# Order of work at the seams of a fused attention and mixture-of-experts kernel

### What is the reference?

```python
x = x + ln(attn(ln(x)))            # x: 2 x 4096 x 256
x = x + ln(ffn(ln(x)))

# attn: groups of 64 tokens, QK = 64, H = 512
qk = silu(x @ Wqk.T + bqk); v = silu(x @ Wv.T + bv)
quad_q, lin_q, quad_k, lin_k = rope(qk[..., None, :] * gamma + beta)
quad_out = relu(quad_q @ quad_k.T / 64 + bias) ** 2 @ v       # inside each group
lin_out  = lin_q @ (lin_k.T @ v / n)                          # over the whole sequence
out = ln((silu(x @ Wg.T + bg) * (quad_out + lin_out)) @ Wo.T + bo)

# ffn: 32 experts, 4 of them per token out of the best 4 of 8 groups, capacity 1280
scores = softmax(x @ wg.T); w, idx = top4(scores)
dest = expert * 1280 + running position of the token in its expert
out = sum over the 4 experts of w * (silu(xe @ w1) * (xe @ w3)) @ w2
out += (silu(x @ sw1) * (x @ sw3)) @ sw2                      # shared expert, all tokens
```

### What does the change do?

It alters the order of items in the lists of the engines, and one bank: the logits of `step_both` are written to bank 6 and not to bank 2 beside the counts. In pass b the first gate of the next block is computed ahead of the output projection. The queries of block 8 go ahead of the second half of its neighbour's projection, and the values of block 8 are computed at the end of pass b. The statistics of x for blocks 9 and 10 move behind the gated products. The load and the split of the shared expert's weights move from block 14 to block 9. In `step_both` and `step_tail` the third and first layer norm's statistics go ahead of the second's, the square roots wait for the last of them, and in the tail these parts are spread behind the shared pieces. GpSimd's scatters are the same, in other portions.

```diff
--- before.py
+++ after.py
@@ -246,6 +246,7 @@
         SET = {"eps": 2, "bmat": 9, "q": 12, "vb": 19, "v": 22, "gb": 23}
 
         LAG = 4
+        ALL_SC, HALF_SC = TB * TOPK, TB * TOPK // 2
         TAIL = (6, 6, 6, 14)
 
         def attention(eng, name, first_a, step_a, last_a, first_b, step_b, step_both, step_tail, last_b):
@@ -388,6 +389,10 @@
                 if m < NB - 1:
                     sp.wait_ge(p_lo, g * KH)
                     load_v(g + 1)
+                if g == NB + 1:
+                    load_w((sw1, sw3, sw2))
+                    for n in range(GC):
+                        load_c(n)
                 if g == NB - 4:
                     load_x(xa, NB, ld_x)
                 if on[3]:
@@ -395,11 +400,6 @@
                 if on[2]:
                     store_x2(g - 2)
                     load_x(xb, g - 1, ld_xb)
-                if g == NBLK - 2:
-                    sp.wait_ge(p_lo, (NB + 1) * KH)
-                    load_w((sw1, sw3, sw2))
-                    for n in range(GC):
-                        load_c(n)
                 if g == NB - 3:
                     next_x(NB + 1)
                 if g == NB - 2:
@@ -485,12 +485,12 @@
 
         @block.gpsimd
         def _(pool):
-            def scatter(g, half):
-
-                q, HJ = g % NRB, TB * TOPK // 2
-                if half == 0:
+            def scatter(g, first, last):
+
+                q = g % NRB
+                if first == 0:
                     pool.wait_ge(d_rec, g + 1)
-                for j in range(half * HJ, (half + 1) * HJ):
+                for j in range(first, last):
                     pool.indirect_dma_start(
                         xe_d, bass.IndirectOffsetOnAxis(ap=dsti[q][:, j:j + 1], axis=0), rowb[q][:, j // TOPK, :], None,
                         bounds_check=NSLOT - 1, oob_is_err=False).then_inc(st_row[q], 16)
@@ -532,7 +532,7 @@
                 if m < NB - 1:
                     heads(g + 1)
                 if g >= NB:
-                    scatter(3 + m // 2, m % 2)
+                    scatter(3 + m // 2, m % 2 * HALF_SC, (m % 2 + 1) * HALF_SC)
 
             def last_a(b):
                 pass
@@ -557,21 +557,23 @@
                 if g == NB - 2:
                     normalise(NB + 1)
                 if g == NB - 1:
-                    scatter(NB - 6, 1)
-                if on[4] and g != NB - 1:
-                    scatter(g - 4, 0)
-                if on[4] and g != NB - 1 and g != NB - 2:
-                    scatter(g - 4, 1)
+                    scatter(NB - 6, HALF_SC, ALL_SC)
+                if g == NB - 2:
+                    scatter(g - 4, 0, HALF_SC)
+                elif on[4] and g != NB - 1:
+                    scatter(g - 4, 0, ALL_SC)
                 if g == NB:
-                    scatter(NB - 1, 0)
-                    scatter(NB - 1, 1)
+                    scatter(NB - 1, 0, ALL_SC)
 
             def step_both(g, m, on):
                 normalise(g + 2)
                 heads(g + 1)
-                scatter(3 + m // 2, m % 2)
                 if on[1]:
+                    scatter(3, 0, 6)
                     weigh_rows(g - 1)
+                    scatter(3, 6, HALF_SC)
+                else:
+                    scatter(3 + m // 2, m % 2 * HALF_SC, (m % 2 + 1) * HALF_SC)
 
             def step_tail(g, m, on, sh):
                 if on[1]:
@@ -771,9 +772,11 @@
                                                bias=nm[:, first + t:first + t + 1], scale=rs[:, first + t:first + t + 1])
                 ins.then_inc(done, 1)
 
-            def roots(g, on):
-
-                if on[1]:
+            def roots(g, on, weighed_last=False):
+
+                if weighed_last and on[2]:
+                    act.wait_ge(d_st2, g - 1)
+                elif on[1]:
                     act.wait_ge(d_st1, g)
                 elif on[3]:
                     act.wait_ge(d_st3, g - 2)
@@ -857,26 +860,30 @@
                 if on[3]:
                     norm_3(g - 3)
                 if g == NB - 1:
-                    silu_u(NB, 0)
+                    silu_u(NB, 2)
                 if on[2]:
                     norm_2(g - 2, on[3])
                 if on[1]:
                     norm_1(g - 1, on[2])
                 out_rows(g, on[1])
-                if g == NBLK - 2:
+                if g == NB - 1:
+                    for t in range(TB):
+                        values(NB, t)
+                if g == NB + 1:
                     split_w(0, 0)
 
             def step_both(g, m, on):
                 x_out(g + 1, 5)
                 turn(g - 4, 0)
                 if on[3]:
-                    roots(g, on)
+                    roots(g, on, True)
                     scales(0, g)
                     norm_3(g - 3)
                 query_high(g, m)
                 silu_u(g + 1, 5)
-                for t in range(TB):
-                    values(g, t)
+                if m > 0:
+                    for t in range(TB):
+                        values(g, t)
                 expo(g - 4)
                 sqrt_x(g + 3)
                 if on[2]:
@@ -885,21 +892,23 @@
                     norm_1(g - 1, on[2])
 
             def step_tail(g, m, on, sh):
+                shared(sh[0])
+                turn(g - 4, 6)
+                shared(sh[1])
                 if on[3]:
-                    roots(g, on)
-                shared(sh[0])
+                    roots(g, on, True)
+                shared(sh[2])
                 if on[3]:
                     scales(1, g)
                     norm_3(g - 3)
-                turn(g - 4, 6)
-                shared(sh[1])
+                shared(sh[3])
                 if on[2]:
                     norm_2(g - 2, on[3])
-                shared(sh[2])
+                expo(g - 4)
+                shared(sh[4])
                 if on[1]:
                     norm_1(g - 1, on[2])
-                expo(g - 4)
-                for n in sh[3:]:
+                for n in sh[5:]:
                     shared(n)
                 if m == NB + 2:
                     split_w(1, 1)
@@ -1312,10 +1321,6 @@
                 gated(g, 1, on[1])
                 if on[2]:
                     add_bias(g - 2)
-                if g == NB - 2:
-                    x_stats(NB + 1)
-                if g == NB - 1:
-                    x_stats(NB + 2)
                 gated(g, 2, on[1])
                 if on[4]:
                     less_max(g - 4, routing, 6, 0)
@@ -1324,6 +1329,10 @@
                 gated(g, 3, on[1])
                 if g == NBLK - 1:
                     e_low(0, 0, 0)
+                if g == NB - 2:
+                    x_stats(NB + 1)
+                if g == NB - 1:
+                    x_stats(NB + 2)
                 if on[3]:
                     stats_3(g - 3)
                 if on[1]:
@@ -1349,25 +1358,25 @@
                     rotate(NB)
                 if on[4]:
                     slots(g - 4, 7, 0)
-                if g == NBLK - 2:
+                if g == NB + 1:
                     split_w(0, 0)
 
             def step_both(g, m, on):
                 routing = Own(dve, o_rt, (g - 4) * 10)
-                if on[2]:
-                    add_bias(g - 2)
-                    stats_2(g - 2)
                 if on[3]:
                     stats_3(g - 3)
                 if on[1]:
                     stats_1(g - 1)
+                if on[2]:
+                    add_bias(g - 2)
+                    stats_2(g - 2)
                 if m > 0:
                     slots(g - 5, 2, TB * E)
                 if on[3]:
                     scales(0, g)
                 q_and_k(g)
                 q_low(g)
-                less_max(g - 4, routing, 2, 0)
+                less_max(g - 4, routing, 6, 0)
                 groups(g - 4, routing)
                 x_stats(g + 3)
                 rotate(g + 1)
@@ -1380,26 +1389,26 @@
 
             def step_tail(g, m, on, sh):
                 routing = Own(dve, o_rt, (g - 4) * 10)
-                if on[2]:
-                    add_bias(g - 2)
-                    stats_2(g - 2)
+                shared(sh[0])
                 if on[3]:
                     stats_3(g - 3)
                 if on[1]:
                     stats_1(g - 1)
-                shared(sh[0])
+                shared(sh[1])
+                if on[2]:
+                    add_bias(g - 2)
+                    stats_2(g - 2)
+                shared(sh[2])
                 if on[3]:
                     scales(1, g)
-                shared(sh[1])
                 less_max(g - 4, routing, 6, 0)
                 groups(g - 4, routing)
-                shared(sh[2])
+                shared(sh[3])
                 experts(routing)
+                shared(sh[4])
                 weights(g - 4)
                 if on[2]:
                     add_x(g - 2, on[3])
-                shared(sh[3])
-                shared(sh[4])
                 slots(g - 4, 7, 0)
                 if g - 4 == NBLK - 1:
                     empties()
```

(26 more changed lines are left out.)

### What did one profiled run look like?

The page is one execution under the profiler, slowest core; times in us unless marked ns, Lnnn a source line. Parts: engine busy times, 40 slices in busy tenths (PEclk is TensorE's granted clock), DMA queues, the critical chain, the costliest instruction groups (busy, mean ns, idle before and its releaser), DMA issues.

```text
span 1780.9 us, 30317 instructions
## 1 busy us (share of the span) xinstructions
PE 1601.2 (90%) x11005; PEld 1390.0 (78%) x11005; DVE 997.1 (56%) x3034; ACT 915.3 (51%) x1692; POOL 965.7 (54%) x730
## 2 busy tenths in 40 slices
PE   4999999877999998688998999999999999999920
PEld 4565776665556776578998999999999999999920
DVE  5453147778751468656644555555555555555547
ACT  2342355554432465565544555555555555555545
POOL 2431014866885127544353777777667677776630
PEclk8999999978999999799999999999999999999965
DMA  4233334535446245354345676776877766766567
GB/s 157 95 131 121 121 113 159 202 125 178 166 167 214 95 155 195 118 163 154 122 169 170 164 164 144 176 170 145 191 171 184 168 149 160 164 156 150 117 160 247
DMA packets 176372, 279.14 MB, mean 157 GB/s; under 512 B 38459, under 2 KB 123879, under 8 KB 170589
## 3 DMA queue, kind: packets, MB, share of 16 engines
q1 hardware_dynamic: 107088, 193.91, 33.2%
q0 software_dynamic: 63168, 73.94, 19.8%
q10 hardware_dynamic: 5968, 9.34, 2.0%
HBM read 144.47 MB, written 186.52 MB: 186 GB/s over the span
## 4 chain that ended last, share of the span: by engine, by line
PE 77%; DVE 10%; ACT 7%; DMA 2%; POOL 2%; issue 2%; ACTq 0%; POOLq 0%; SPq 0%; DVEq 0%
PE bank L1493 14%; PE bank L1491 14%; PE bank L1492 14%; PE bank L1546 6%; PE bank L1654 5%; PE bank L1586 5%; PE bank L1704 4%; PE bank L1523 3%; PE bank L1672 3%; ACT yt L953 2%; DVE st L963 2%; PE bank L1512 1%; PE bank L1691 1%; DVE x2r L1445 1%; DMA xa<-in_x 1%
## 5 line engine op out<-in xcount | busy, mean ns | idle before, releaser
L622 POOL DMA_INDIRECT y_d<-eo,sx x320 | 501.6, 1567 | 239.0 <-ACT eo L923 125.4
L1491 PE MATMUL bank<-eh,wh 128*128 128x256 f32 x1536 | 452.7, 295 | 0.0
L1493 PE MATMUL bank<-eh,wl 128*128 128x256 f32 x1536 | 437.0, 284 | 0.0
L1492 PE MATMUL bank<-el,wh 128*128 128x256 f32 x1536 | 436.8, 284 | 0.0
L494 POOL DMA_INDIRECT xe_d<-row,dsti x256 | 268.2, 1048 | 137.6 <-issue 73.3
L1492 PEld LDWEIGHTS bank<-el,wh 128*128 128x128 f32 x1536 | 297.3, 194 | 0.0
L1491 PEld LDWEIGHTS bank<-eh,wh 128*128 128x128 f32 x1536 | 297.1, 193 | 0.0
L1493 PEld LDWEIGHTS bank<-eh,wl 128*128 128x128 f32 x1536 | 296.4, 193 | 0.0
L1142 DVE TENSOR_TENSOR hf<-bank,sa 128x512 f32<-128x512 f32 x192 | 132.3, 689 | 186.6 <-ACT sa L727 186.6
L727 ACT ACTIVATE sa<-bank 128x512 f32<-128x512 f32 x192 | 114.6, 597 | 226.3 <-PE bank L1493 226.2
L1491 PE MATMUL bank<-wh,hh 128*128 128x256 f32 x768 | 218.1, 284 | 1.4 <-DVE hl L1147 1.4
(11 more groups left out here) (197 smaller groups left out, 2874.6 us busy)
## 6 DMA issues: line engine op xcount, KB each, us to landing
xg<-xe_d SPq DMA_DIRECT2D x160, 289.0 KB, 3.1
wld<-in_w SPq DMA_DIRECT2D x96, 256.0 KB
vt_d<-vt SPq DMA_DIRECT2D x16, 1024.0 KB, 4.1
vt<-vt_d SPq DMA_DIRECT2D x16, 1024.0 KB, 7.6
xa<-in_x SPq DMA_DIRECT2D x16, 512.0 KB, 4.0
xt_d<-xt SPq DMA_DIRECT2D x16, 512.0 KB, 3.9
xt<-xt_d SPq DMA_DIRECT2D x16, 512.0 KB, 5.8
xb<-in_x SPq DMA_DIRECT2D x16, 512.0 KB, 5.2
```

Source lines behind the costliest of these rows:

```text
L622: pool.indirect_dma_start(y_d, bass.IndirectOffsetOnAxis(ap=sx[buf][:, t, 0:1], axis=0), eo[buf][:, t, :], None, bounds_check=NT - 1, oob_ ...
L1491: nc.tensor.matmul(dst_, ah, bh, start=start, stop=False, **kw)
L1492: nc.tensor.matmul(dst_, ah, bl, start=False, stop=False, **kw)
L1493: return nc.tensor.matmul(dst_, al, bh, start=False, stop=stop, **kw)
```

### How long did it take before?

| | |
|---|---|
| median of 3 runs | 1783.39 us (1777.8 to 1784.6) |
| profiled execution | 1782.66 us, span 1780.9 us |
| TensorE busy over the span | 1601.2 us (90%) |
| VectorE, ScalarE, GpSimd busy | 997.1, 915.3, 965.7 us |
| the chain that ended last, by engine | PE 77%, DVE 10%, ACT 7%, DMA 2%, POOL 2% |
| TensorE's wait for the first expert rows (`xg`), at 935 us | 6.4 us |
| VectorE busy in the 20 us stretches from 360 to 460 us | 14.05, 17.04, 14.70, 17.12, 17.16 us |
| VectorE, ScalarE busy in the stretch from 580 to 600 us | 6.96, 8.31 us |

### What happened to the run time?

Run time went down by 1.0%.

The changed kernel took 1764.55 us (median of 4 runs, 1761.35 to 1766.9) against 1783.74 us for the kernel before on the same chip: the ratio is 0.9895, with a 95% interval of 0.9879 to 0.9911. It is 19 us faster. The forecast was 1735 us with a range of 1716 to 1757, so the direction was right and the gain less than half of the 48 us in the sum. The profiled execution took 1764.51 us, with a span of 1762.7 us.

The account below looks back on a forecast made before the run. In the first 940 us the kernel was taken as bound by TensorE where fed and by waits at the seams between passes. Terms 13 + 12 + 4 + 8 + 2 + 9 = 48 us off 1783.4 gave 1735 us, range 1716 to 1757.

Parts of the forecast that it names:

- The projection: Next block's gate between last blend and output projection: the 16.2 us wait for `og` nearly goes, counted as 13 us.
- The weights' split: Shared weights' split, which held gates for 8.4 us, moves to a half-idle block: 8 us, and 2 for the clock.
- The seam: Seam to block 8: TensorE's waits for heads (12.1 us) and slot numbers (10.8 us) shrink, 12 of the 23 us counted.
- The clock at the seam: Seam to block 8: TensorE ran at a granted clock of 0.66 to 0.77; shorter gaps give 4 us back.
- The drain: Drain: `el` was late by 18.8 us in 7 waits; shared pieces ahead of the statistics give 9 us.
- The first expert rows: Drain: the 6.4 us wait for the first expert rows stays, since the last slots keep their place among the pieces.
- The forecast's rival: Seam and drain: delayed VectorE, ScalarE, GpSimd chain brings waits back, eating projection gains: 1795 us; slower by over 0.5%: 0.03.

### Why was the prediction wrong?

**The main cause.** The forecast booked TensorE's waits at the seam and in the drain as time to be had (12 + 4 and 9 of its 48 us), and both gave nothing. The kernel before with only the three outer parts of the change (next gate ahead of the projection, statistics of x behind the gated products, shared weights at block 9) took 1762.86 us, level with the whole change's 1764.55 us, both against about 1783 us. So those three parts made the whole gain, and the reordering at seam and drain together added nothing to it.

**The projection, forecast 13 us: right.** The wait for `og`, the gated product ahead of the output projection, fell from 16.2 to 0.3 us. TensorE's lead over the kernel before grew by 7.3 us in the first pass b and by 5.1 us in the second, 12.4 us in all. A part of the wait had returned as six waits of 0.9 us for `gsb`: the gate of the next block goes into a bank that ScalarE must first have read. How much of it the moved statistics of x gave, no run separates.

**The weights' split, forecast 8 + 2 us: right.** The lead grew by 9.5 us in the part of pass b where the 8.4 us wait for the gates had stood. The gate right behind that wait had taken 3.78 us, and takes 1.98 us in the changed kernel.

**The seam, forecast 12 + 4 us: this is the step that failed.** It took the 10.8 us wait for slot numbers and the 12.1 us for heads as idle time of which other TensorE work would remove half. Of the latter, 9.3 us was one wait at the start of the kernel, outside the seam (it is still there, 9.4 us); only 2.9 us stood at the seam. The idle at the seam was instead 21.3 us before (10.8 for slot numbers, 5.3 for `yo`, 2.9 for heads, 2.3 for `hit`) and 19.1 us after, under other names: values 9.7, tables 4.7, `hit` 3.5, `u` 1.2. From the last projection of sequence 0 to the first gate of sequence 1 it took 191.1 us before and 190.8 us after. In the changed kernel's waits of that stretch:

```profile
PE bank L1553 <- ACT vt L677: 9.7, 3, 5.9
PE bank L1562 <- DVE kkt L1025: 4.7, 1, 4.7
PE bank L1726 <- DVE hit L1219: 3.5, 1, 3.5
PE bank L1511 <- ACT u L669: 1.2, 1, 1.2
```

Why the waits came back: TensorE's list alone does not set the length of the seam. Between the heads of block 8 and those of block 12 the changed kernel has 6.9 us less of TensorE's work (at full clock), since the values of block 8 are done ahead of it, and yet it took 103.8 us against 104.7. VectorE was busy 89.1 us of that, and 87.0 before: its work is the same, in another order. With each rotation of blocks 9 to 12 narrowed to one tile of four (9.7 us off VectorE's list, TensorE's work untouched) the time from the last projection to the first gate fell by 7.6 us and the kernel became 7.0 us faster. With half of the products of the values left out (13.8 us off TensorE's list, VectorE's work untouched) it brought 1.2 and 3.0 us. So VectorE's list is the tighter one, but the runs do not show it to be the only one. Two executions with the same code at the seam differed by 2.2 us there, and TensorE's relief did shorten the stretch between the heads, by 7.3 us (3.6 against the other execution), before it was lost again behind it. The chain of work that ended last in that stretch of the changed kernel, summed by engine, holds about 42 us of TensorE, 24 of VectorE, 13 of ScalarE and 17 of GpSimd and its scatters; with TensorE relieved it holds 6 us of TensorE and 46 of VectorE. Work taken off one engine hands the chain to the next. The forecast had the number (VectorE busy 14 to 17 of every 20 us) and used it as a discount, half of the wait instead of nearly all.

The Trainium skill, Perfetto Trace Analysis, section Identifying the Most-Contended Engine, says to find the engine with the highest occupancy and optimize that one first, and to judge TensorE not by its matmuls' busy time but by its use of peak arithmetic or the busy share of its weight loads; in its Optimization Strategy it says that this engine may change from regime to regime. The traces agree: by plain busy time TensorE and VectorE stand level at the seam (93.0 and 95.1 of 109.8 us in the changed kernel), by weight loads TensorE has 61.2 us, and relieving VectorE was what paid.

One thing stays open: one of the three new waits for values, 5.9 us, goes back to ScalarE waiting 4.9 us for GpSimd's scatter to free a row buffer. GpSimd was busy 80 of 109.8 us, so it may be the next bound behind VectorE; no run relieved it alone. With VectorE relieved one wait for values of 8.6 us was left there.

**The clock at the seam, forecast 4 of the 16 us: not given back.** The mean granted clock was 0.84 before and 0.83 after in that stretch, with nearly as much idle time as before, only elsewhere. The clock also makes TensorE's busy time a poor witness: with 13.8 us of its work left out, its busy time from the last projection to the first gate fell by only 7.3 us, from 171.6 to 164.3, at a mean granted clock of 0.85 instead of 0.90.

**The drain, forecast 9 us: it lost 2.9.** The waits for `el`, which VectorE makes for each shared piece, fell only from 18.8 to 16.9 us; VectorE's work in the drain is the same in either order (120.4 and 119.6 us busy). And a new wait came, 7.0 us of TensorE in one place. The sum into x2 now stands behind two more shared pieces on VectorE; its store stands ahead of the stores of the shared results in SyncE's list, so five of these were held until 797.94 us; ScalarE had no free `ez` buffer for 7.4 us, and TensorE no free bank. With those stores put ahead of the store of x2 the wait was gone, the drain took 201.1 us instead of 206.3 and the kernel 1757.01 us. The forecast looked at the lists of the computing engines and not at SyncE's, whose order in the drain the change had left alone; there lay the cost. Against the 203.4 us of the kernel before, the new order of the drain is then worth 2.3 us, a quarter of what was forecast; two kernels with the same drain (the one before and the one with the outer parts alone) differed by 0.5 us.

**The first expert rows: right.** That wait stayed at 6.4 us.

**The other way the time could have gone.** The forecast's rival was that the chain through VectorE, ScalarE and GpSimd sets the steps at seam and drain and that TensorE's waits come back under other names. For the seam and most of the drain that is what happened. Its price of 1795 us was wrong, as it let the chain eat the gain at the projection too, and that gain of 12.4 us stayed whole.

**What the miss comes to.** Projection, split and first expert rows came out as counted (12.4 + 9.5 us, where the sum had 13 + 10); the seam gave 0.3 of 16 us and the drain -2.9 of 9. That makes 19.3 us in all, as measured.

### What carries over to other kernels?

Before idle time of an engine is booked as a gain, compare the busy time of every other engine in that stretch with its length: here VectorE was busy 86% of the seam, and moving work on TensorE's list only renamed the waits. When an item moves later on one engine, look in the lists of all others, those that only issue transfers too, for what stands behind its consumer. And add up the lead at a few common items of the two timelines, stretch by stretch, at points where both have done the same work: it shows which part of a mixed change pays.

### What did the runs show of the hardware?

A copy of 4 elements per partition on VectorE took 2.91 us once at the seam, where it mostly takes 0.16 us. It overlaps in time with a multiplication of GpSimd. From the changed kernel's timeline, VectorE:

```profile
397.35 2.91 DVE L1241 COPY row<-tok_id 128x4 int32<-128x4 int32 x1
...
426.37 0.16 DVE L1241 COPY row<-tok_id 128x4 int32<-128x4 int32 x1
```

and GpSimd:

```profile
397.85 2.37 POOL L544 TENSOR_TENSOR yb<-yb,w2b 128x1024 f32<-128x1024 f32 x1
```

The copy ends (400.26 us) when the multiplication does (400.22 us). It took 2.90 and 2.89 us in the same place in the run with the stores moved and in that with less work for TensorE, again ending with the multiplication. With VectorE's rotations narrowed it came 2.1 us ahead of the multiplication, which starts at 396.41 us there, and took its usual time:

```profile
394.27 0.16 DVE L1242 COPY row<-tok_id 128x4 int32<-128x4 int32 x1
```

The Trainium skill, SBUF — State Buffer, section SBUF: two separate sides, states that VectorE and GpSimd share a pair of ports as an exclusive lock: a GpSimd operation, or one of VectorE in a 2-port mode or with two inputs in SBUF, gets it for its whole instruction if it starts first, while the other is blocked. The trace agrees with it in the end times. It does not show who was first: the copy's row starts 0.50 us ahead of the multiplication's and still ends with it. No run took the multiplication away.

Nor is it a rarity of the new order. In the kernel before, in the changed one and in the one with the outer parts alone, seven operations of VectorE at the seam last over 0.8 us longer than the shortest of their like, about 9 to 11 us together, each beside an operation of GpSimd. If they are all held up in this way, that much of VectorE's busy time there is waiting. It does not explain the 3.6 us between two runs with the same code at the seam: both have seven such operations, this copy among them.

The other surprise was the clock behind a gap. Windows of the kernel with half of the products of the values left out:

```profile
465.00:470.00 5.00, 2.27 (x25) 2.03 (x26) 4.72 (x25) 1.54 (x2) 3.78 (x5) 0.90 0.45 174
470.00:475.00 5.00, 5.00 (x24) 4.93 (x24) 4.25 (x19) 0.61 (x2) 4.35 (x7) 0.50 0.35 118
475.00:480.00 5.00, 5.00 (x9) 2.31 (x8) 0.46 (x2) 0.71 (x2) 4.92 (x4) 0.58 0.35 107
480.00:485.00 5.00, 5.00 (x15) 2.23 (x14) 4.92 (x14) 1.34 (x3) 3.94 (x5) 1.00 0.16 59
```

TensorE was busy 2.27 of the 5 us up to 470 us, having waited 2.7 us for VectorE's `hit`, and then ran some 10 us at half clock (1.2 GHz) while it was busy throughout; from 480 us on the clock is 1.00 again. The changed kernel has no gap there and ran at 1.00 in all of these windows from 465 us on. So the work left out at the seam, where TensorE was not the only bound, came back in part as 5.5 us of slower work behind it.
